# Halves or one full-width product: within-chunk channels of a state-space mixer, a second Toeplitz slot and another prologue order

### What is the reference?

```python
def s4d_kernel(log_dt, log_A_real, A_imag, C_real, C_imag, length):
    dt = jnp.exp(log_dt)[:, None]
    A = -jnp.exp(log_A_real) + 1j * A_imag
    dtA = A * dt
    C = (C_real + 1j * C_imag) * (jnp.exp(dtA) - 1.0) / A
    vand = jnp.exp(dtA[:, :, None] * jnp.arange(length, dtype=jnp.float32))
    return 2.0 * jnp.einsum('dn,dnl->dl', C, vand).real

def mix(x, ...):                       # y = causal convolution of x with K, by FFT
    k_f = jnp.fft.rfft(K, n=2 * L)
    y = jnp.fft.irfft(jnp.fft.rfft(x_t, n=2 * L) * k_f[None], n=2 * L)[:, :, :L]
    return gelu(y) @ W.T + b

x = x + layernorm(mix(layernorm(x)))
x = x + layernorm(ffn(layernorm(x)))   # h = gelu(t @ w1[e] + b1[e]);  h @ w2[e] + b2[e]
```

### What was edited?

Half of the channels of a group (q = 4 to 7) now multiply K and x in fp32 in one product, while the other half keep the three fp16 products; so only half of K and of x is split. K lies in DRAM as 32-bit words, each an fp32 value or a pair of halves. Temporaries of the prologue share one buffer, which later becomes a second slot for the Toeplitz matrices. The weights of all groups are made at once. In the prologue and in the loop, the orders of the engines' programs change; `kernel_values`, `upper_k` and `lower_k` run one group further ahead of the rest.

```diff
@@ -102,8 +118,12 @@
         row = C * D
         z = big[:, 0:(C - 1) * D].rearrange("p (s c q k b) -> p s c q k b", s=2, c=C - 1, q=GQ, k=2)
         sprod = big[:, row:row + (C - 1) * D].rearrange("p (h k q c) -> p h k q c", h=2, k=2, q=GQ)
-        toep = big[:, 2 * row:4 * row].bitcast(F16).rearrange("p (d i k) -> p d i k", d=GC, k=2)
-        xg = big[:, 4 * row:6 * row].bitcast(F16).rearrange("p (s k d c) -> p s k d c", s=2, k=2, d=GC)
+        toeps = [at.bitcast(F16).rearrange("p (d i k) -> p d i k", d=GC, k=2)
+                 for at in (big[:, 2 * row:4 * row], temps[:, 0:2 * row])]
+        weights = big[:, 7 * row:7 * row + 2 * Q * 2 * J].rearrange("p (k q m) -> p k q m", k=2, q=Q)
+        toeps_full = [at.rearrange("p (d i) -> p d i", d=GC) for at in (big[:, 2 * row:4 * row], temps[:, 0:2 * row])]
+        ksb_full = ksb[:].rearrange("p t k -> p (t k)").bitcast(F32)
+        xg = big[:, 4 * row:5 * row].bitcast(F16).rearrange("p (s k d c) -> p s k d c", s=2, k=2, d=HC)
 
         tabs = [tab[:, 0], tab[:, 1], big[:, 6 * row:7 * row].rearrange("p (k q t) -> p k q t", k=2, q=GQ)]
         psY = psum("psY", [P, J, GQ, CB])
...
                 sp.wait_ge(k_lo, g + 1)
                 for u in range(HQ):
                     rows = slice(g * GC + 2 * J * u, g * GC + 2 * J * u + 2 * J)
-                    sp.dma_start(io["kpad"][rows, 0:P], ksb[N * u:N * u + 2 * J]).then_inc(k_stored, 16)
+                    sp.dma_start(io["kpad"][rows, 0:P], ksb_full[N * u:N * u + 2 * J]).then_inc(k_stored, 16)
                 sp.wait_ge(k_stored, 64 * g + 64)
-                if g > 0:
-                    sp.wait_ge(toep_used, g)
+                if g >= 2:
+                    sp.wait_ge(toep_used, g - 1)
+                elif g == 1:
+                    sp.wait_ge(late_done, CARRIES_AT)
+                    sp.wait_ge(out_of_w, 2)
                 else:
                     sp.wait_ge(norm_act, ACT_PARTS)
                     sp.wait_ge(norm_pool, POOL_PARTS + B)
                     sp.wait_ge(norm_dve, DVE_PARTS)
 
-                src = bass.AP(io["kpad"].tensor, g * (GC * 4 * P), [[2, P], [4 * P, GC], [1, 2 * P]])
-                sp.dma_start(toep.rearrange("s d i k -> s d (i k)"), src).then_inc(toep_in, 16)
+                src = bass.AP(io["kpad"].tensor, g * (GC * 2 * P), [[1, P], [2 * P, GC], [1, P]])
+                sp.dma_start(toeps_full[g % 2], src).then_inc(toep_in[g % 2], 16)
 
         @block.gpsimd
...
@@ -236,17 +258,19 @@
                     tt(mag[:, g % 2, :, P - 2 * n:P - n], mag[:, g % 2, :, P - n:P],
                        powers[:, k, group(g)].unsqueeze(2).broadcast_to([P, GQ, n]), ALU.mult).then_inc(mag_step, 1)
 
-            def kernel_weights(g):
-                if g == 0:
-                    pool.wait_ge(late_done, WEIGHTS_AT)
-                if g >= 2:
-                    pool.wait_ge(k_done, g - 1)
+            def kernel_weights():
+
+                pool.wait_ge(norm_pool, POOL_PARTS + B)
+                pool.wait_ge(norm_act, ACT_PARTS)
+                pool.wait_ge(norm_dve, DVE_PARTS)
+                pool.memset(weights, 0.0).then_inc(zeroed, 1)
+                pool.wait_ge(zeroed, 1)
+                pool.wait_ge(late_done, WEIGHTS_AT)
                 for k in range(2):
                     for half in range(2):
-                        tt(weights[:, g % 2, k, half::2, half * J:half * J + J],
-                           mask.unsqueeze(1).broadcast_to([P, HQ, J]),
-                           cw[:, k, g * GQ + half:(g + 1) * GQ:2].unsqueeze(2).broadcast_to([P, HQ, J]),
-                           ALU.mult).then_inc(w_ready, 1)
+                        tt(weights[:, k, half::2, half * J:half * J + J],
+                           mask.unsqueeze(1).broadcast_to([P, Q // 2, J]),
+                           cw[:, k, half:Q:2].unsqueeze(2).broadcast_to([P, Q // 2, J]), ALU.mult).then_inc(w_ready, 1)
 
...
@@ -322,7 +344,7 @@
                     act.wait_ge(norm_pool, POOL_PARTS + B)
                     act.wait_ge(norm_dve, DVE_PARTS)
                     act.wait_ge(norm_act, ACT_PARTS)
-                act.activation(xg[:, g % 2, 0], xn[:, g * GC:(g + 1) * GC], ACT.Copy).then_inc(x_hi, 1)
+                act.activation(xg[:, g % 2, 0], xn[:, g * GC:g * GC + HC], ACT.Copy).then_inc(x_hi, 1)
 
             def evacuate(g, i):
                 act.wait_ge(turned, ROUNDS * g + i + 1)
...
@@ -333,7 +355,8 @@
                 act.wait_ge(k_done, g + 1)
                 if g >= 1:
                     act.wait_ge(k_stored, 64 * g)
-                act.activation(ksb[:, :, 0], psK[:, 0:P], ACT.Copy).then_inc(k_hi, 1)
+                act.activation(ksb[0:HP, :, 0], psK[0:HP, 0:P], ACT.Copy)
+                act.activation(ksb_full[HP:P], psK[HP:P, 0:P], ACT.Copy).then_inc(k_hi, 1)
 
             def normalise(b, chunks):
                 act.wait_ge(nmr_ready, SEGMENT_OF[b] + 1)
...
@@ -360,28 +384,32 @@
             act.activation(pairs[:, 2, 1], w[:, 8], ACT.Sin, scale=-TWO_PI)
             act.wait_ge(centre_angle, 2)
             act.activation(pairs[:, 2, 0], w[:, 18], ACT.Sin, scale=-TWO_PI, bias=half_pi[:]).then_inc(centre_ready, 1)
+            normalise(0, SOON)
             trigonometry(0)
-            act.wait_ge(w_turned, 1)
+            for b in (1, 2, 4, 6):
+                normalise(b, SOON)
+            normalise(5, range(2))
+            normalise(7, range(4, C - 1))
+            for i in range(ROUNDS):
+                evacuate(0, i)
+            upper_k(0)
             act.activation(sh["wp"][:, 0], ps_w, ACT.Copy, scale=W_SCALE).then_inc(w_hi, 1)
             act.activation(sh["bias"][:], ps_bias, ACT.Copy)
             act.activation(sh["b1"][:], ps_b1, ACT.Copy).then_inc(out_of_w, 1)
-            for b in (0, 1, 2, 4, 6):
-                normalise(b, SOON)
-            normalise(7, range(4, C - 1))
-            for g in range(-1, G + 1):
+            upper_x(0)
+            trigonometry(1)
+            trigonometry(2)
+            upper_k(1)
+            for g in range(G + 1):
                 if there(g - 1):
                     gelu(g - 1)
-                for i in range(ROUNDS):
                     if there(g + 1):
-                        evacuate(g + 1, i)
-                    if there(g + 1) and i == 0:
                         upper_k(g + 1)
                 if there(g + 1):
+                    for i in range(ROUNDS):
+                        evacuate(g + 1, i)
                     upper_x(g + 1)
-                if g == -1:
-                    trigonometry(1)
-                    trigonometry(2)
-                if g >= 0 and there(g + 3):
+                if there(g + 3):
                     trigonometry(g + 3)
                 if there(g):
                     act.activation(warm[:, g + 1:g + 2], warm[:, 0:1], ACT.Gelu)
...
@@ -403,14 +431,15 @@
 
                 if g == 0:
                     pe.wait_ge(psk_zeroed, 1)
-                pe.wait_ge(w_ready, 4 * g + 4)
+                    pe.wait_ge(w_ready, 4)
+                pe.wait_ge(tab_done, 2 * g + 2)
                 if g >= 1:
                     pe.wait_ge(k_lo, g)
                 for half in range(2):
                     for k in range(2):
                         for u in range(HQ):
                             q = 2 * u + half
-                            last = pe.matmul(psK[N * u:N * u + 2 * J, 0:P], weights[:, g % 2, k, q],
+                            last = pe.matmul(psK[N * u:N * u + 2 * J, 0:P], weights[:, k, g * GQ + q],
                                              tabs[g % 3][:, k, q], start=(half == 0 and k == 0),
...
@@ -440,15 +469,18 @@
                 if g == 0:
                     pe.wait_ge(par_step, EARLY)
                     pe.wait_ge(out_of_w, 2)
-                pe.wait_ge(toep_in, 16 * g + 16)
+                pe.wait_ge(toep_in[g % 2], 16 * (g // 2) + 16)
                 pe.wait_ge(x_lo, g + 1)
                 for j in range(J):
                     if g >= 1:
                         pe.wait_ge(gelu_done, J * g - J + j + 1)
-                    for q in range(GQ):
+                    for q in range(HQ):
                         for n, (tk, xk) in enumerate(TERMS):
-                            last = pe.matmul(psY[:, j, q], toep[:, J * q + j, :, tk], xg[:, g % 2, xk, J * q + j],
+                            last = pe.matmul(psY[:, j, q], toeps[g % 2][:, J * q + j, :, tk], xg[:, g % 2, xk, J * q + j],
                                              start=(q == 0 and n == 0), stop=False, skip_group_check=True)
+                    for q in range(HQ, GQ):
+                        last = pe.matmul(psY[:, j, q], toeps_full[g % 2][:, J * q + j], xn[:, g * GC + J * q + j],
+                                         start=False, stop=False, skip_group_check=True)
                 last.then_inc(toep_used, 1)
 
             def between(g):
...
@@ -481,17 +513,23 @@
             for k in range(KD):
```

(117 more changed lines are left out.)

### Where does the old version spend its time?

The page is one execution under the profiler, slowest core; times in us unless marked ns, Lnnn a source line. Parts: engine busy times, 40 slices in busy tenths (PEclk is TensorE's granted clock), DMA queues, the critical chain, the costliest instruction groups (busy, mean ns, idle before and its releaser), DMA issues.

```text
span 661.0 us, 15356 instructions
## 1 busy us (share of the span) xinstructions
PE 535.7 (81%) x6162; PEld 402.8 (61%) x6162; DVE 524.6 (79%) x1217; ACT 400.9 (61%) x661; POOL 169.0 (26%) x234
## 2 busy tenths in 40 slices
PE   3002388777885657999999999999999999999993
PEld 2001276666675424677767777777777777776673
DVE  4989999999993476778888888888888888888443
ACT  2764375666631346766766766767766766767542
POOL 1899443232000022112212211302302212112000
PEclk9555779788896669999999999999999999999997
DMA  7900414454554623303313323222232223100001
GB/s 225 338 2 0 121 39 111 124 131 130 132 147 114 208 95 95 96 1 96 130 40 97 92 77 97 68 101 96 64 103 97 63 99 101 40 5 30 33 33 63
DMA packets 71922, 61.76 MB, mean 93 GB/s; under 512 B 1904, under 2 KB 69680, under 8 KB 71856
## 3 DMA queue, kind: packets, MB, share of 16 engines
q1 hardware_dynamic: 71856, 60.83, 30.5%
HBM read 52.17 MB, written 8.65 MB: 92 GB/s over the span
## 4 chain that ended last, share of the span: by engine, by line
PE 58%; DVE 5%; ACT 2%; POOL 1%; issue 1%; ACTq 0%; POOLq 0%
PE ps_f L1047 25%; PE ps_a L1030 23%; PE ps_z L1009 7%; PE ps_yT L998 2%; PE ps_hT L1019 2%; POOL rstd_c L874 1%; DVE xres L1145 1%; DVE w L1168 1%; DVE stats_c L1149 1%; DVE zproj L1111 1%; DVE yT L1107 0%; ACT hin L908 0%; DVE a L1164 0%; ACT a L925 0%; ACT a L928 0%
## 5 line engine op out<-in xcount | busy, mean ns | idle before, releaser
L1030 PE MATMUL ps_a<-hT,w 128*128 128x512 f16 x768 | 188.3, 382 | 3.8 <-ACT a L928 2.3
L1047 PE MATMUL ps_f<-w,a 128*128 128x256 f16 x1536 | 187.3, 273 | 0.0
L1047 PEld LDWEIGHTS ps_f<-w,a 128*128 128x128 f16 x1536 | 151.3, 98 | 28.3
L925 ACT ACTIVATE a<-ps_a,b_now 128x512 f16<-128x512 f32 x128 | 87.9, 687 | 119.7 <-PE ps_a L1030 119.3
L874 POOL TENSOR_TENSOR rstd_c<-var,minus_half_c 128x4 f32<-128x4 f32 x48 | 63.8, 1330 | 349.2 <-DVE var L1103 349.2
L1164 DVE TENSOR_TENSOR a<-a 128x512 f16<-128x512 f32 x128 | 87.0, 688 | 76.2 <-ACT a L928 75.8
L1030 PEld LDWEIGHTS ps_a<-hT,w 128*128 128x128 f16 x768 | 75.4, 99 | 70.2 <-ACT a L928 2.7
L928 ACT ACTIVATE a<-ps_a,b_now 128x512 f32<-128x512 f32 x128 | 87.2, 681 | 0.7 <-DVE a L1164 0.7
L399 PE MATMUL psT<-constants,tab 128*128 128x128 f32 x96 | 22.0, 370 | 55.1 <-DVE tab L550 40.2
L1009 PE MATMUL ps_z<-wp,yT 128*128 128x256 f16 x384 | 50.6, 285 | 8.8 <-DVE yT L1107 4.7
L399 PEld LDWEIGHTS psT<-constants,tab 128*128 128x128 f32 x96 | 14.2, 184 | 59.6 <-DVE tab L550 40.7
(11 more groups left out here) (170 smaller groups left out, 845.4 us busy)
## 6 DMA issues: line engine op xcount, KB each, us to landing
big<-kpad SPq DMA_DIRECT2D x8, 2048.0 KB, 10.2
w_raw<-in_L_ffn_w_dram SPq DMA_DIRECT2D x16, 1024.0 KB, 5.3
big<-in_L_attn_x_dram SPq DMA_DIRECT2D x8, 1024.0 KB, 11.6
xin<-in_L_attn_x_dram SPq DMA_DIRECT2D x16, 512.0 KB, 5.2
out_dram<-ff SPq DMA_DIRECT2D x16, 512.0 KB, 2.9
b<-in_L_ffn_b_dram SPq DMA_DIRECT2D x8, 128.0 KB, 4.7
kpad<-ksb SPq DMA_DIRECT2D x32, 4.0 KB
local<-in_const_dram SPq DMA_DIRECT2D x1, 290.0 KB, 3.2
```

What stands on the lines that cost most here:

```text
L925: act.activation(a16[:, k % 2, 0, f], ps_a[:, f % A_BANKS], ACT.Gelu_apprx_tanh, scale=1.0 / W_SCALE, bias=b)
L1030: last = pe.matmul(ps_a[:, f % A_BANKS], w1[:, k // 2, wk, h, f * P:(f + 1) * P], hT[:, k % 2, xk, h].rearrange("p t n -> p (t n)"), start ...
L1047: last = pe.matmul(ps_f[:, r, t], a16[:, k % 2, ak, f, tokens], w2[:, k // 2, wk, f], start=(t == 0 and f == 0 and n == 0), stop=(t == 1 a ...
```

### How fast was the old version?

| what | value |
|---|---|
| median of 3 runs | 662.37 us (661.14 to 663.78) |
| the profiled execution | 662.78 us, span 661.0 us |
| granted TensorE clock, mean | 0.91 |
| TensorE busy | 535.7 us (81%) |
| VectorE busy | 524.6 us (79%) |
| ScalarE busy | 400.9 us (61%) |
| GpSimd busy | 169.0 us (26%) |
| DMA, mean rate | 93 GB/s |

### What happened to the run time?

The kernel now needs 0.77% more time.

The changed kernel takes 668.27 us (median of 16 runs, 664.49 to 675.42) against 662.75 us of the kernel before (median of 16 runs taken beside them). The ratio is 1.0077, with a 95% interval from 1.006 to 1.0095: it is slower by 0.8%. The profiled execution has a span of 665.2 us, against 661.0 us before.

What follows compares the result with a forecast made beforehand. It took a closed loop through VectorE and ScalarE, about 19.6 us a pass, to bound the passes with a trigonometry. Terms +10 +3 +1 -1 -6 were summed as about +6 us, giving 668 us, range 658 to 677.

Steps and rivals of the forecast that it cites:

- the passes with a trigonometry: Four to five passes of the channel-group loop, each about 19.6 us, 3 us longer than before: +9 to +13 us, summed as +10.
- the pass behind them: The loop pass after those with a trigonometry: about +3 us.
- +1, -1: Two small terms in the prediction's sum, in us, which it does not assign to a place by name.
- the second slot: At the last group: the second Toeplitz slot removes most of the 6.98 us wait for its load, about 6 us.
- the loop: Through VectorE and ScalarE: lower_k waits for upper_k, behind Gelu, trigonometry and the same pass's phases; about 19.6 us a pass.
- the fp32 products stay off the path: On TensorE: the fp32 products were claimed not to set the time; no size given.
- The prologue: Before the loop: new order fills VectorE's 2.52 us wait, but lower_k(1) waiting for trigonometry(2) eats 2.5 us, perhaps 2 more.
- the saving of 1.1 us in `lower_x`: On VectorE in each pass: the 2.29 us lower_x is halved, alone worth 9 us, but disappears in the wait.
- the prediction's other side: In the loop: upper_k early enough that lower_k does not wait, passes of 15.3 us, about 645 us; no separate chance given.

### Why was the prediction right?

**Prediction and measurement.** Predicted were 668 us, slower by about 6; measured were 668.27 us, slower by 5.5. The direction and its main cause were right. That the total fits to less than 1 us is in part luck: the terms of the sum, as written, give +7 us and not +6 (+10 for the passes with a trigonometry, +3 for the pass behind them, +1, -1, and -6 for the second slot), the first was too large, and the second came true by another cause than the loop.

**The main cause.** The changed kernel is slower because VectorE, at the end of each pass over a channel group, waits for a copy (`upper_k`, the upper halves of K) that ScalarE makes only after a Gelu, and this Gelu stands behind a trigonometry whose phases VectorE computed in the middle of the same pass. The trace has 24.4 us of this wait in seven waits, and none in the kernel before. With nothing but the waiting operation (`lower_k`, VectorE's subtraction for the lower halves) put behind the next recurrence, the kernel took 662.09 us, 0.9967 of the kernel before (0.9935 to 0.9999), against 1.0077 as changed.

**The closed loop.** The prediction summed the loop from rows of the kernel before: recurrence, tables and phases 10.7 us, then trigonometry, Gelu and copies, and the next recurrence; a pass of 19.6 us. Measured: 19.12 to 19.19 us in the five passes with a trigonometry.

**The size of the passes' loss was too large.** It was put at 9 to 13 us for the passes with a trigonometry, by comparing 19.6 us with the 16.5 us of one pass of the kernel before. That pass was the shortest of its kind: the first four took 18.84, 17.65, 17.56 and 17.60 us. Measured: 7.7 us. The last pass before the final group became 1.3 us shorter, for which the sum named no reason.

**The pass behind them.** It was to lose about 3 us and lost 3.1 (17.79 against 14.68 us), but not to the loop, since it has no trigonometry. `lower_k` waits there too, 4.1 us, but the Gelu ahead of its copy waits 8.54 us for the `between`, which stands behind a `within` made longer by the fp32 products. With all channels as three fp16 products and the Toeplitz loads moved behind the `between`, `within` began at the same time, was done 2.2 us sooner, and the pass took 15.13 us. So the prediction's statement that the fp32 products stay off the path failed here, and its number was right by luck.

**The end.** The second slot was to save about 6 us where the last group waits for its load: 5.2 us measured, 20.13 down to 14.93 us. With both slots at one address the kernel took 682.44 us, 14 us more than as changed: 6.5 us from the later start, and the rest because TensorE, after idling 5.61 us for the load, ran the last group at its lower clock. So the slot's worth, in this order of work, is larger than its wait. In the kernel before, the lower clock behind the 6.98 us wait cost only 1.7 us: the last `within` took 4.66 us for 2.97, and the `between` its usual 3.79.

**The prologue.** It was to gain 2.5 us and lose that and a little more to the wait for a trigonometry ahead of `lower_k(1)`. The first recurrence starts 0.9 us later, with a wait of 3.44 us at that place. The new order did not quite fill VectorE's wait of 2.52 us for GpSimd: 1.39 us of it are left.

**lower_x and the fp32 products off the path.** With all channels as three fp16 products and the loads moved away from `within`, the kernel took 668.65 us, against 668.27 as changed, although `lower_x` was back at its full size, and passes 1 to 4 took 18.9 us, against 19.2: the saving of 1.1 us in `lower_x` lies in the wait. But "off the path" holds only in the passes with a trigonometry, and with little to spare. `within` grew from 2.97 to about 5.2 us by the fp32 products, and when `lower_k` was moved and waited little, the pass stopped at 16.75 us, set by the chain Gelu - copies - states - `within` - `between`, and not at the 15.3 us that the prediction gave for VectorE alone. So the prediction's other side, 645 us, was not reached: that run took 662.09 us. With the copies ahead of the Gelu on ScalarE, the same chain, longer by `kernel_values`, held the passes at up to 18.9 us, and the kernel took 669.05 us.

**What the prediction did not have.** With all channels as three fp16 products and nothing else moved, the kernel took 675.5 us. In its trace the 96 products of a `within` stop for 2.1 to 3.1 us and go on 7 to 10 us after the 2 MB Toeplitz load of the next group was issued, and the `between` behind such a gap takes 6.5 to 7.1 in place of 3.79 us. In the kernel before, which has one slot, a load goes out only after the `within` that uses the slot, and the next `within` waits for the load, so that they do not meet. Moving the loads of five groups took the gaps out of the `within` and `between` of groups 1 to 5, and the kernel came down to 668.65 us. So these gaps hang on a load beside the products. The place in TensorE's program counts too: with `lower_k` moved as well, which leaves that program as it is and shifts its times, the gaps of groups 2 to 6 stand behind the very same products. What TensorE lacks in a gap no row tells; the profile calls it "issue". The Trainium skill, "Runtime: NRT & Kernel Launch", section "Instruction fetch mechanics", says that an engine's sequencer streams its instructions in blocks through a DMA queue of its own, at a cost that is mostly hidden. That would fit a gap beside a large load, and gaps at fixed places of the program that move on from group to group (after 86, 67 and 49 of 96 products), but no run here shows the fetch, so it stays open. The changed kernel, half of its channels in fp32, has no such gap in its loop, although its loads run beside its `within` too; with `lower_k` moved it has one of 1.76 us, in `kernel_values`. Whether it is spared by its slower products or by their places was not tried.

### What carries over to other kernels?

When work is moved ahead in one engine's program ("one group further ahead"), follow its releaser through the other engine's order: here an operation of 0.3 us moved to the end of a pass tied the pass to whatever stood in front of it on ScalarE, and a saving of 1.1 us a pass on the busiest engine vanished in the new wait. Sum such a loop from the rows of the kernel before, over several passes and not over one, and look which chain comes next: taking the wait away gave 2.4 us a pass, and no more, because TensorE was next. A wait of TensorE costs more than its length where the work behind it then runs at the lower clock: a start later by 6.5 us cost 14 us here.

### What did the runs show of the hardware?

- A product with a 128x128 fp32 operand and 64 fp32 columns is recorded as two matmuls and took 0.23 us: eight records start at 146.76 in the changed kernel, and the next work at 147.68. Three fp16 products of the same size took 0.09 us: twelve start at 146.40, and the next work at 146.76; the kernel before has 96 in 2.97 us. The granted clock was 1.00 from 146 to 148 us. One full-width product in place of three halves cost TensorE two and a half times their time. The records' own times (1.08 and 0.53 us) overlap.
- TensorE's granted clock was 1.00 in the stretch of 200 to 220 us of the changed kernel, and the last `between` took 3.79 us. After 5.61 us of idle time for a load it was 0.50 in the stretch of 220 to 240 us of the kernel with one slot, and the same `between` took 7.09 us: these are the levels of 2.4 and 1.2 GHz. The Trainium skill, "TensorE: Matmul & The Clock Gate", section "What's actually happening", names the same two levels and says that idling brings the lower one; in this stretch the trace agrees, 7.09 / 3.79 = 1.87. Idle time was not all: with `lower_k` moved, the clock was 0.50 from 204 to 220 us after a wait of 0.76 us for a Gelu, and in the changed kernel it stayed at 1.00 after the same wait. What brought it down there no row tells.
- The lower clock did not last equally long. The kernel before, after its 6.98 us wait, ran 96 fp16 products in 4.66 us and the `between` behind them in 3.79. In the three kernels with half of the channels in fp32 whose last group ran at the lower clock (one slot; `lower_k` moved; copies ahead of the Gelu), the `between` behind the `within` still took 7.09 us. Whether the fp32 products are the reason was not tried.
- Beside a 2 MB load with rows of 512 bytes, runs of independent products stopped for 0.9 to 3.1 us without any semaphore: fp16 ones in `within`, fp32 ones in `between`. They went on 6 to 11 us after the load's issue; such loads took 10.3 to 10.5 us to land (medians).
